# Head, side work and fetches in another order around the expert loads

## The edit

In the head, X's first half comes in two transfers; the gate and both transposed halves of x are issued by ScalarE; VectorE begins with the statistics and makes the constants behind them; TensorE waits for the gate alone; ScalarE takes group 0's exponential ahead of its copy of the second half's logits; group 0's row stores are issued by SP. The tables `hot`, `there` and `brow` are made in two halves of the tokens' axis, and TensorE's inversion starts with the first. The second half's statistics (seven steps) run ahead of the first load, and its root stands among the first fetches. VectorE, ScalarE and TensorE each have a table of steps for each load, and GpSimd has fixed numbers of fetches.

```diff
         @block.sync
-            sp.dma_start(X[:, 0:TH, :], xv[:, 0:TH, :]).then_inc(s_x[0], 16)
+            for part, c in enumerate((slice(0, TH // 2), slice(TH // 2, TH))):
+                sp.dma_start(X[:, c, :], xv[:, c, :]).then_inc(s_x[part], 16)
             sp.dma_start(CT[:], consts).then_inc(s_const, 16)
-            sp.dma_start(turned_x[:, 0:half], xt[:, 0:half]).then_inc(s_xtr[0], 16)
-            sp.dma_start(GATE[:], gate).then_inc(s_const, 16)
             sp.dma_start(BIAS[:], bias.partition_broadcast(P)).then_inc(s_const, 16)
-            sp.dma_start(X[:, TH:TILES, :], xv[:, TH:TILES, :]).then_inc(s_x[1], 16)
-            sp.dma_start(turned_x[:, half:], xt[:, half:]).then_inc(s_xtr[1], 16)
+            sp.dma_start(X[:, TH:TILES, :], xv[:, TH:TILES, :]).then_inc(s_x[2], 16)
...
+            for i in range(3, KT, 4):
+                sp.wait_ge(s_xr, i + 1)
+                rows_store(sp, 0, i)
...
         def route_scalar(eng, g):
-                if t % 4 == 3:
+                if t % 4 == 3 and g > 0:
...
         @block.scalar
+            act.dma_start(GATE[:], gate).then_inc(s_gate, 16)
+            act.dma_start(turned_x[:, 0:half], xt[:, 0:half]).then_inc(s_xtr[0], 16)
+            act.dma_start(turned_x[:, half:], xt[:, half:]).then_inc(s_xtr[1], 16)
             act.wait_ge(s_lg, 1)
             act.copy(raw[:, 0:EXPERTS * (TH + 1)], PS[7][:, 0:EXPERTS * (TH + 1)]).then_inc(s_lge, 1)
+            side = route_scalar(act, 0)
+            for _ in range(17):
+                next(side)
             act.wait_ge(s_lg, 2)
...
         @block.vector
-            dve.wait_ge(s_const, 48)
+            side = route_norm(dve, 0, 0)
+            for part in range(2):
+                dve.wait_ge(s_x[part], 16)
+                next(side)
+                next(side)
+            next(side)
+            next(side)
+            dve.wait_ge(s_const, 32)
...
+            second = chained(route_norm(dve, 1, 1), route_vector(dve, 1, 1))
+            for _ in range(7):
+                next(second)
             expert_vector(dve, 0, HALVES * NL,
-                          (chained(route_norm(dve, 1, 1), route_vector(dve, 1, 1)), early(0), NL - 2),
+                          (second, by_load(0, VECTOR), NL - 2),
                           (done, late(1, 2, 15, 21, 22), -1))
...
         def route_tensor(eng, g):
-            eng.wait_ge(s_hot, 4 * (g + 1))
             for i in range(KT):
+                if i % (KT // 2) == 0:
+                    eng.wait_ge(s_hot, 6 * g + 3 + 3 * (i // (KT // 2)))
...
+        def expert_gpsimd(eng, g, root, ahead, first, second, results):
+            ins, more, outs = gathers_in(eng, g), gathers_in(eng, g + 1), gathers_out(eng, g)
+            for n in range(ahead):
+                if n == 4:
+                    root_gpsimd(eng, root, 1)
+                next(ins)
+            for j in range(2 * NL):
+                wait(eng, s_xt, g * NL + j + 1)
+                for _ in range(first(j)):
+                    next(ins, None)
+                for _ in range(second(j)):
+                    next(more, None)
+                for _ in range(results(j)):
+                    next(outs, None)
...
+        VECTOR = (15, 0, 3, 3, 3, 15, 3, 3, 3, 2, 1, 1, 1, 19, 0, 1)
+        SCALAR = (0, 17, 0, 0, 0, 0, 24, 3, 4, 3, 3, 4, 3, 3, 4, 2)
+        TENSOR = (0, 0, 0, 0, 0, 39, 0, 0, 0, 0, 0, 33, 0, 2)
+        def by_load(g, table):
+            return lambda i: table[i - g * NL] if 0 <= i - g * NL < len(table) else 0
...
+            outs = expert_gpsimd(pool, 0, 1, 12, spread((0, 14, 2)),
+                                 spread((16, NL + 3, 2), (NL + 3, 2 * NL, 2, 1, 1)), spread((NL + 4, NL + 20, 1)))
...
+            outs = expert_gpsimd(pool, 2, 7, 8, spread((0, 2, 3), (2, 15, 2)),
+                                 spread((16, NL + 3, 3, 3, 2), (NL + 3, 2 * NL, 1)),
+                                 spread((NL + 3, NL + 15, 1, 1, 2), (NL + 15, 2 * NL, 2)))
```

More of the change, by code:

```diff
@@ L190, in build @@
         MAXIMA = (PS[3], PS[4], PS[7])
-        s_x = [sem(f"s_x{h}") for h in range(HALVES)]
-        s_const = sem("s_const")
+        s_x = [sem(f"s_x{c}") for c in ("0a", "0b", "1")]
+        s_const, s_gate = sem("s_const"), sem("s_gate")
         s_wl = [sem(f"s_wl{r}") for r in range(WRING)]
@@ L401, in route_vector @@
             yield
[L402 to L408, removed]
-            for c in range(2):
-                part = slice(c * P // 2, (c + 1) * P // 2)
-                eng.tensor_tensor(hot[:, part, :], posb[:].unsqueeze(1).to_broadcast([P, P // 2, KT]),
-                                  count[:, part, :], ALU.is_equal).then_inc(s_hot, 1)
+            for c in range(2):
+                part = slice(c * KT // 2, (c + 1) * KT // 2)
+                nk = [P, NT, KT // 2]
+                link(eng, eng.tensor_tensor(there[:, :, part], tileb[:, part].unsqueeze(1).to_broadcast(nk),
+                                            count[:, 0:NT, part], ALU.is_equal))
+                eng.tensor_tensor(brow[:, 0, :, part], there[:, :, part], tokb[:, part].unsqueeze(1).to_broadcast(nk),
+                                  ALU.mult).then_inc(s_hot, 1)
+                eng.tensor_scalar(brow[:, 1, :, part], there[:, :, part], CT[:, C_PART:C_PART + 1], None,
+                                  ALU.mult).then_inc(s_hot, 1)
+                yield
+                eng.tensor_tensor(hot[:, :, part], posb[:, part].unsqueeze(1).to_broadcast([P, P, KT // 2]),
+                                  count[:, :, part], ALU.is_equal).then_inc(s_hot, 1)
                 yield
@@ L437, in raw_logits @@
             flat = rows[:].rearrange("p k t d -> p (k t d)")
-            if h == 0:
-                eng.matmul(where[:, 0:EXPERTS], ones, GATE[:], start=True, stop=True)
             for i in range(TH):
@@ L443, in raw_logits @@
                                   start=True, stop=True)
+            if h == 0:
+                eng.wait_ge(s_const, 32)
+                last = eng.matmul(where[:, 0:EXPERTS], ones, GATE[:], start=True, stop=True)
             last.then_inc(s_lg, 1)
@@ L483, in route_scalar, with rows_store @@
                                scale=factor[:, k, t:t + 1]).then_inc(s_xr, 1)
-                if t % 4 == 3:
+                if t % 4 == 3 and g > 0:
                     eng.wait_ge(s_xr, KT * g + i + 1)
-                    eng.dma_start(routed_rows[h].rearrange("(t p) d -> p t d", p=P)[:, i - 3:i + 1, :],
-                                  xn[:, t - 3:t + 1, :]).then_inc(s_xn[t // 4], 16)
+                    rows_store(eng, h, i)
                 yield
+        def rows_store(eng, h, i):
+            t = i % TH
+            eng.dma_start(routed_rows[h].rearrange("(t p) d -> p t d", p=P)[:, i - 3:i + 1, :],
+                          xn[:, t - 3:t + 1, :]).then_inc(s_xn[t // 4], 16)
         def root_gpsimd(eng, n, h, t=slice(0, TH)):
@@ L985, in stack @@
                        .then_inc(s_stack[q][c], 16)
[L989 to L1004, removed]
-                    next(ins, None)
[L1006 to L1011, removed]
-                pass
[L1013 to L1030, removed]
+        def expert_gpsimd(eng, g, root, ahead, first, second, results):
[7 more added lines that the diff above has]
+                for _ in range(first(j)):
+                    next(ins, None)
+                for _ in range(second(j)):
+                    next(more, None)
+                for _ in range(results(j)):
+                    next(outs, None)
+            for _ in more:
+                pass
+            return outs
@@ L1032, in late, with spread @@
+        def spread(*parts):
+            return lambda j: sum(counts[j % len(counts)] for start, end, *counts in parts if start <= j < end)
+        VECTOR = (15, 0, 3, 3, 3, 15, 3, 3, 3, 2, 1, 1, 1, 19, 0, 1)
[3 more added lines that the diff above has]
+            return lambda i: table[i - g * NL] if 0 <= i - g * NL < len(table) else 0
         def late(g, ticks, *loads):
@@ L1045, in _ @@
             xv = x.rearrange("(t p) d -> p t d", p=P)
-            sp.dma_start(X[:, 0:TH, :], xv[:, 0:TH, :]).then_inc(s_x[0], 16)
+            for part, c in enumerate((slice(0, TH // 2), slice(TH // 2, TH))):
+                sp.dma_start(X[:, c, :], xv[:, c, :]).then_inc(s_x[part], 16)
             sp.dma_start(CT[:], consts).then_inc(s_const, 16)
-            turned_x = rows[:].rearrange("p k t d -> p (k t d)")
-            half = TH * P
-            sp.dma_start(turned_x[:, 0:half], xt[:, 0:half]).then_inc(s_xtr[0], 16)
-            sp.dma_start(GATE[:], gate).then_inc(s_const, 16)
             sp.dma_start(BIAS[:], bias.partition_broadcast(P)).then_inc(s_const, 16)
-            sp.dma_start(X[:, TH:TILES, :], xv[:, TH:TILES, :]).then_inc(s_x[1], 16)
-            sp.dma_start(turned_x[:, half:], xt[:, half:]).then_inc(s_xtr[1], 16)
+            sp.dma_start(X[:, TH:TILES, :], xv[:, TH:TILES, :]).then_inc(s_x[2], 16)
```

(56 more changed lines are left out.)

## What the kernel has to compute

```python
x = x + 0.5 * ffn(layernorm(x))
x = x + attention(layernorm(x))            # 16 heads of 8, all 256 positions of a sequence
x = x + 0.5 * ffn(layernorm(x))

def ffn(xf):
    scores = softmax(xf @ gate_w.T)                     # 8 experts
    _, sel = top_k(scores + expert_bias, 2)
    top_scores = take_along_axis(scores, sel).reshape(-1)
    order = argsort(sel.reshape(-1), stable=True)
    routed = xf[order // 2] * top_scores[order][:, None]
    # rows of expert e: h = silu(routed @ w1[e]) * (routed @ w3[e]);  h @ w2[e]   (hidden 352)
    return zeros_like(xf).at[order // 2].add(routed_out)
```

## Baseline

| what | value |
| --- | --- |
| median of three runs | 846.4 us |
| the profiled execution's own time, and its span | 845.06 us, 843.3 us |
| TensorE busy | 644.5 us, 76% |
| VectorE, ScalarE, GpSimd busy | 437.0, 394.6, 301.6 us |
| chain that ended last | PE 52%, DVE 18%, ACT 9%, issue 8%, POOL 5%, DMA 4% |
| granted TensorE clock, mean | 0.896 |
| first up-projection (L602) of the loads before the attention | starts at 61.7 us |
| first up-projection of the loads behind the attention | starts at 589.95 us |
| last copy of a load's result (L665) | starts at 791.45 us |

### Its profile

How to read it: one execution, slowest core, us unless ns; L and a number is a source line. 1 busy time by engine, 2 the same in 40 slices (tenths; PEclk the granted TensorE clock), 3 DMA queues, 4 the chain that set the end, 5 groups by cost and what they waited for, 6 DMA issues and landing times.

```text
span 843.3 us, 14693 instructions
## 1 busy us (share of the span) xinstructions
PE 644.5 (76%) x4966; PEld 479.4 (57%) x4966; DVE 437.0 (52%) x1115; ACT 394.6 (47%) x926; POOL 301.6 (36%) x311
## 2 busy tenths in 40 slices
PE   4337989999986468887988998675798989789500
PEld 4226878988873124444545554334587978779400
DVE  3724571222345578987988888673457122223211
ACT  0332673433432147766767777583257333334200
POOL 4026553556412443034000000102654255664474
PEclk9999999999995579999989999885799899999855
DMA  6153796778745344344423432015379567667422
GB/s 229 38 181 103 200 260 176 226 204 234 223 117 176 97 129 125 103 129 141 136 89 100 140 116 91 2 47 169 72 211 276 146 197 228 193 180 219 135 76 62
DMA packets 114747, 126.03 MB, mean 149 GB/s; under 512 B 12464, under 2 KB 96944, under 8 KB 114416
## 3 DMA queue, kind: packets, MB, share of 16 engines
q1 hardware_dynamic: 88688, 98.05, 38.7%
q0 software_dynamic: 9088, 18.63, 8.9%
q10 hardware_dynamic: 16896, 8.39, 3.3%
HBM read 89.37 MB, written 35.39 MB: 148 GB/s over the span
## 4 chain that ended last, share of the span: by engine, by line
PE 52%; DVE 18%; ACT 9%; issue 8%; POOL 5%; DMA 4%; another core or an unknown queue 2%; SPq 1%; ACTq 1%; POOLq 0%; DVEq 0%
PE banks L624 10%; PE banks L602 8%; PE banks L607 7%; PE banks L612 7%; DVE mx L917 5%; PE banks L823 5%; POOL rows L541 3%; ACT xn L482 3%; ACT PT L837 3%; PE banks L796 2%; PE banks L592 2%; PE banks L442 2%; PE banks L753 1%; DMA routed_rows<-xn 1%
## 5 line engine op out<-in xcount | busy, mean ns | idle before, releaser
L521 POOL DMA_INDIRECT xe<-routed_rows,idx x156 | 151.1, 969 | 210.9 <-DMA routed_rows<-xn 78.2
L917 DVE TENSOR_REDUCE mx<-banks 128x2 f32<-128x512 f32 x256 | 162.7, 683 | 25.1 <-PE banks L798 19.1
L541 POOL DMA_INDIRECT rows<-slots_out,slot x128 | 123.1, 961 | 105.3 <-ACT PT L837 32.3
L837 ACT ACTIVATE PT<-banks 128x512 f32<-128x512 f32 x256 | 140.4, 603 | 41.1 <-PE banks L809 31.9
L675 DVE TENSOR_TENSOR hidT<-banks,act 96x256 f32<-96x256 f32 (+1 forms) x92 | 35.0, 380 | 233.1 <-ACT act L657 180.9
L624 PE MATMUL banks<-WR,hidT 128*128 128x128 f32 x936 | 120.8, 276 | 3.9 <-issue 2.1
L624 PEld LDWEIGHTS banks<-WR,hidT 128*128 128x128 f32 x936 | 112.9, 193 | 7.3 <-issue 5.1
L602 PE MATMUL banks<-xeT,WR 128*128 128x256 f32 (+1 forms) x368 | 91.3, 372 | 22.7 <-issue 21.8
L492 POOL TENSOR_TENSOR rough<-var,half_power 128x16 f32<-128x16 f32 (+1 forms) x8 | 18.4, 2294 | 216.9 <-DVE var L258 216.9
L607 PE MATMUL banks<-xeT,WR 128*96 128x256 f32 (+1 forms) x368 | 87.6, 362 | 6.3 <-DVE hidT L675 6.3
L612 PE MATMUL banks<-xeT,WR 128*128 128x256 f32 (+1 forms) x368 | 86.3, 358 | 0.0
(11 more groups left out here) (155 smaller groups left out, 849.5 us busy)
## 6 DMA issues: line engine op xcount, KB each, us to landing
WR<-in_experts SPq DMA_DIRECT2D x92, 544.0 KB
stacks<-split SPq DMA_DIRECT2D x32, 384.0 KB
slots_out<-ye SPq DMA_DIRECT2D x156, 64.0 KB
routed_rows<-xn ACTq DMA_DIRECT2D x32, 256.0 KB
QS<-stacks SPq DMA_DIRECT2D x64, 112.0 KB
KS<-stacks SPq DMA_DIRECT2D x64, 112.0 KB
xe<-routed_rows,idx POOLq DMA_INDIRECT x156
rows<-in_xt SPq DMA_DIRECT2D x2, 1024.0 KB, 9.5
```

Of the source, the lines that this page charges most:

```text
L521: eng.indirect_dma_start(xe[:, i % XR, a, :], None, routed_rows[h], bass.IndirectOffsetOnAxis(ap=idx[h][:, tile:tile + 1], axis=0))\
L541: eng.indirect_dma_start(rows[:, k, t, :], None, slots_out[h], bass.IndirectOffsetOnAxis(ap=slot[h][:, k, t:t + 1], axis=0))\
L837: eng.activation(PT[:, u % 4, 1 - k].rearrange("p t n -> p (t n)"), PS[f % 3], ACT.Exp, scale=scale).then_inc(s_exp2, 1)
L917: eng.tensor_reduce(mx[:, :, e, pair], MAXIMA[f % 3][:, :].rearrange("p (q n) -> p q n", q=2), AX.X, ALU.max).then_inc(s_max, 1)
```

## Forecast, written ahead of the run

The prediction took the head's serial chain, TensorE starved in the first loads, and late waits in the loads behind the attention as bounds. Its terms, 10 + 10 + 10 + 2 = 32 us, gave 814 us, range 804 to 827.

## On the chip

Faster: a run takes 0.77% less time than it did.

The kernel after takes 841.3 us (median of 10 runs, 837.2 to 842.2), the kernel before 846.9 us (10 runs): ratio 0.9923, with a 95% interval of 0.9906 to 0.9941 (it is an estimate of its own, the two medians give 0.993). By the medians it is 5.7 us faster. The profiled execution took 840.23 us with a span of 838.4 us.

What follows compares the result with a forecast made beforehand.

Steps and rivals of the forecast that it cites:

- The head: Start to first load at 61.7 us: earlier TensorE start, earlier exponential, eight issues off ScalarE, indices off the end; 10 us.
- Statistics and side steps ahead of the attention: First loads: statistics ahead of the first load and steps dealt out per engine, about 8 us; 2 more where tables are made.
- The same behind the attention: Loads behind the attention: they have the same program as those ahead, so another 10 us.
- Late weights: Late in the loads behind the attention: TensorE's waits without shown releaser are late weights under many fetches; steadier fetches give 2 us.
- The way to a slower kernel: Loads of either loop: TensorE runs into weights competing with more fetches, little head gain, about 852 us; chance of slower 0.03.

## Looking back

### Why the prediction was wrong

The prediction was 814 us, between 804 and 827, as a sum of 10 us in the head, 10 in the first loads, 10 behind the attention and 2 late in those loads. Measured were 841.3 us.

**The main cause.** The step that failed is that time taken off VectorE's, ScalarE's and TensorE's chains would stay off; the sum has no term for what GpSimd's fetches do to the others. A "load" is one or two tiles of rows with one expert's weights, 46 of them on either side of the attention, and GpSimd issues one indirect DMA for each tile. Wherever it issued many of these one behind the other, TensorE's matmuls ran, but their completions were told to the other engines only 1.8 to 2.5 us behind the last fetch of the series (a silence, below). In the kernel after, a series of fourteen made load 0's result 7.0 us late, and one of thirteen let the completions fall silent for 11.3 us at load 64. Ahead of the attention this took nearly the whole gain: the head and loads 1 to 16 came out 13.8 us shorter, load 0 and loads 17 to 22, where such series lie, 12.3 us longer.

That the series is the cause and no bystander is shown by two kernels. With only the numbers of fetches changed (five ahead of the first load in place of 12 and 8, then about two for each load; the sparse fetches, from here on) the kernel after took 821.7 us, 19.6 us less. And with twelve needless fetches added to that kernel in one series, whose data nobody waits for, three loads took 17.8 us longer, while twelve plain transfers of the same size from SP, four at a time, cost nothing. The change itself lengthened the first series from 12 fetches to 14, and moved the start of the loads under it.

The series aren't the whole of the miss. The kernel before has them too: with the sparse fetches it took 835.1 us, 12.2 us less. So with sparse fetches in both, the change is worth 13.4 us, where it was worth 5.7 with the fetches as they were: 7.7 us of the gain were lost to the series, and some 18.6 of the 32 us were not there with sparse fetches either. These are terms that were too large, the one behind the attention above all. (The sparse kernels still have series of up to eight, so the parting is rough.)

**The head, 10 us.** 7.1 us were measured to the first matmul. The mechanism, shorter waits and the row stores' issues taken off ScalarE, held, and its size was larger than thought: the first fetch was issued 12.0 us earlier. The indices were not kept off the end, though: they are what the first fetch now waits for. What the forecast left out is the landing. The rows of load 0 took 7.3 us to land and not 2.4, probably since the first four weights, 544 KB each, now go out just ahead of them. Then 5.9 of the 7.1 us were lost in load 0's late completion.

**Statistics and side steps ahead of the attention, 10 us.** This was 8 us for VectorE's statistics, taken ahead of the first load, and 2 where the tables are made. The mechanism held: loads 1 to 16 took 64.9 us and not 71.7, and 62.6 against 70.9 us where both kernels have the sparse fetches, a gain of 8.3 us. That the sum came near is luck. Of the 8.3 us, loads 1 to 3 gave 3.3 and loads 11 to 14, where the tables are made, 3.9. The 8 us had been read from 12.8 us between the start of the statistics and a tail matmul at 80.4 us that was taken for the second load's; it is the fourth's, three loads' work lies in between, and in the sparse kernel after the like stretch still takes 9.5 us. In the kernel after, 6.4 us of the gain were lost again in loads 17 to 22, where GpSimd catches up with the second group's rows. From the first matmul to load 45, the kernel after took 195.4 us, the kernel before 189.1.

**The same behind the attention, 10 us.** Here the argument that the same program gains the same failed. The stretch of the loads took 198.6 us and not 201.5. Between the two kernels with sparse fetches there was no gain at all up to load 68 (106.8 us with the change's side steps, 101.6 without). With the change load 64, which stands behind a series of eight fetches there alone, was 5.4 us longer and load 46 2.6 us, and the others together were 2.8 us shorter. So even without those two the term is nearer to 3 than to 10 us. Why load 46 is longer stays open.

**Late weights, 2 us.** The waits without a releaser were read as late weights. The longest, 2.6 us at 675 us, wasn't one: it lies in a series of nine fetches, and ended with a completion that was told 3.5 us behind the recorded end of its matmul. The change's numbers of fetches did gain more than 2 us in the late loads (82.0 us and not 89.4 in the last 23), and with the old numbers put back alone these took 89.3 us; so this gain was there, 7.4 us and not 2, for another reason than late weights.

**The way to a slower kernel** named weights that compete with more fetches at once. More fetches at once did cost time, but twelve needless transfers of their size issued by SP cost none.

What stays open is what the completions wait for. The page "DMA: Bandwidth & Descriptors" of the Trainium skill, section "SWDGE vs HWDGE vs iDMA", states that a DMA issued from GpSimd has its descriptors computed by a program on GpSimd's processors, while those of SP's and ScalarE's DMAs are made by hardware. The traces agree as far as they go: a series on GpSimd held the completions, plain transfers on SP, four at a time, didn't. That the descriptors and TensorE's increments share a path is only a guess, and no run here shows it. The end of a silence mostly lies further behind the last recorded fetch the longer the series is: 1.1 us for five fetches, 1.8 for nine, 2.5 for thirteen, 2.3 for fourteen, 2.1 for sixteen, 4.9 for thirty. That looks like a backlog of work that the profile's spans on GpSimd don't show, which is a guess as well.

### What to carry to other kernels

Before an engine that is off the chain is given more to do ahead, look at how long it issues without a pause. On GpSimd here a long series of indirect DMAs was paid for by TensorE: beside series of five, completions came up to 2.2 us late in the loads ahead of the attention, beside the one of thirteen up to 10.2 us. So rows were better fetched two for each load, by TensorE's own pace, than a dozen ahead. That isn't the best for every stretch: the last 23 loads took 93.5 us that way and 82.0 with the change's own numbers. And a pause must be free: waiting for a landing put GpSimd behind and made later series longer, and the kernel 45 us slower. In the trace the sign is a wait with "remote" or "issue" as its releaser on several engines at one moment, while the matmuls they wait for have long been on record; compare where the matmuls end with where their reader starts, load by load.

### What the hardware showed that was not expected

- TensorE's completions came up to 14.5 us behind the recorded end of its matmuls (108.76 us for 94.2 us, in the series of 16), and at the end of a silence four or five often came within 0.25 us.
- ScalarE's and VectorE's completions showed no such delay: of those on record (about two in three) none was over 0.7 us late in the loads of the kernel after.
- Not every series does it: the kernel before had one of 12 fetches (56.47 to 71.44 us) with a delay of 2.9 us at its end alone. What makes the difference is open.
- A silence also costs clock. TensorE was busy for 1.8 of the 6 us from 66 to 72 us; the granted clock was then 0.54 on the mean of 72 to 82 us, so mostly at the lower of its two levels (1.2 and not 2.4 GHz), and an up-projection of four matmuls took 2.05 us and not 1.10. With the sparse fetches the granted clock was 1.00 in the same stretch.
